# TensorE's loop over experts written out, and block counts limited to 2, 4 and 5

### What is the reference?

```python
# x: (2, 2048, 512) float32
x = x + tanh(g_xattn) * cross_attention(layernorm(x), ctx)      # 16 heads, 77 keys
h = layernorm(x).reshape(4096, 512)
logits = h @ gate_w.T + gate_b                                  # 8 experts, top 1
idx, top_prob = argmax(softmax(logits)), max(softmax(logits))
# each expert keeps its first 640 tokens
hdn  = relu(einsum('ecd,edf->ecf', buf, w1) + b1)               # 512 -> 2048
eout = einsum('ecf,efd->ecd', hdn, w2) + b2                     # 2048 -> 512
x = x + tanh(g_ffn) * eout[idx, pos] * top_prob * kept
```

### Which lines change?

Three things change. The block count of an expert is rounded up to 2, 4 or 5, and only these sizes have a written version of the units; blocks 2 and 3 of the second layer, of the results and of the scatter share one branch. TensorE's loop over pairs of experts becomes a Python loop, so all eight experts stand in its program one after the other; ScalarE, VectorE and GpSimd keep their loops. And `n` and `first` of an expert are carried over from the expert before, in place of two register loads.

```diff
+SIZES = (2, 4, 5)
...
         def for_each_size(eng, n, work):
 
-            for k in range(1, NB + 1):
+            for k in SIZES:
                 with eng.If(n == k):
                     work(k)
...
-        def per_block(eng, n, b, work):
-
-            if b == 0:
-                work(0)
-            else:
-                with eng.If(n > b):
-                    work(b)
+        def for_blocks(eng, n, work):
+
+            for less, more in zip((0,) + SIZES, SIZES):
+                if less == 0:
+                    for b in range(more):
+                        work(b)
+                else:
+                    with eng.If(n > less):
+                        for b in range(less, more):
+                            work(b)
...
-            small(dve.tensor_scalar(nb, counts, float(P), 1.0, ALU.is_gt, ALU.add))
-            for j in range(2, NB):
-                small(dve.scalar_tensor_tensor(nb, counts, float(P * j), nb, ALU.is_gt, ALU.add))
+            small(dve.tensor_scalar(nb, counts, float(P * SIZES[0]), float(SIZES[1] - SIZES[0]), ALU.is_gt, ALU.mult))
+            small(dve.scalar_tensor_tensor(nb, counts, float(P * SIZES[1]), nb, ALU.is_gt, ALU.add))
+            small(dve.tensor_scalar(nb, nb, float(SIZES[0]), None, ALU.add))
...
-            with pe.Fori(0, NE // 2) as it:
+            for it in range(NE // 2):
+                n_next, first_next = blocks_of(pe, it * 2), blocks_before(pe, it * 2)
                 for odd in range(2):
                     e = it * 2 + odd
-                    n, first = blocks_of(pe, e), blocks_before(pe, e)
-                    n_next, first_next = blocks_of(pe, e, 1), first + n
+                    n, first = n_next, first_next
+                    n_next, first_next = blocks_of(pe, e, 1), pe.snap(first + n)
...
-                        for b in range(NB):
-                            per_block(pe, n, b, down)
+                        for_blocks(pe, n, down)
```

More of the change, by code:

```diff
@@ L795, in _ @@
                                     lambda: split2((fq + 1) % 2, e * FQ + (fq + 2)))
-                    for b in range(NB):
-                        per_block(pool, n, b, scatter)
+                    for_blocks(pool, n, scatter)
             pool.wait_ge(y_scattered, blocks_before(pool, 0, NE) * 16 + LAST_ROWS)
@@ L1055, in _ @@
             first_upper(0)
[L1056 to L1064, removed]
+            first_rows(1)
+            with act.If(n0 > 2):
+                first_rows(3)
+            first_upper(1)
+            with act.If(n0 > 2):
+                first_upper(2)
+            with act.If(n0 > 4):
+                first_rows(4)
+            with act.If(n0 > 2):
+                first_upper(3)
+            with act.If(n0 > 4):
+                first_upper(4)
             def first_units(k):
@@ L1070, in _ @@
             with act.Fori(0, NE // 2) as it:
+                n_next, first_next = blocks_of(act, it * 2), blocks_before(act, it * 2)
                 for odd in range(2):
                     e = it * 2 + odd
-                    n, first = blocks_of(act, e), blocks_before(act, e)
-                    n_next, first_next = blocks_of(act, e, 1), first + n
+                    n, first = n_next, first_next
+                    n_next, first_next = blocks_of(act, e, 1), act.snap(first + n)
                     row_loads = it * 16 + 16 * (1 + odd)
@@ L1481, in first_lower @@
                                   hBT[0][0][:, :, j * P:(j + 1) * P].bitcast(F32), ALU.subtract).then_inc(hBT_ready, 1)
[L1483 to L1489, removed]
+            first_lower(0)
+            with dve.If(n0 > 2):
+                dve.wait_ge(xr_loaded[0], 16)
+                dve.tensor_scalar(first_hB[2], xr[0][:, 2, 0:D], xr[0][:, 2, C_RSTD:C_RSTD + 1],
+                                  xr[0][:, 2, C_NMR:C_NMR + 1], ALU.mult, ALU.add).then_inc(row_turned, 1)
+            first_lower(1)
+            with dve.If(n0 > 2):
+                first_lower(2)
+                first_lower(3)
+            with dve.If(n0 > 4):
+                first_lower(4)
             def first_units(k):
@@ L1495, in _ @@
             with dve.Fori(0, NE // 2) as it:
+                n_next, first_next = blocks_of(dve, it * 2), blocks_before(dve, it * 2)
                 for odd in range(2):
                     e = it * 2 + odd
-                    n, first = blocks_of(dve, e), blocks_before(dve, e)
-                    n_next, first_next = blocks_of(dve, e, 1), first + n
+                    n, first = n_next, first_next
+                    n_next, first_next = blocks_of(dve, e, 1), dve.snap(first + n)
                     for fq in range(FQ):
@@ L1532, in _ @@
                         if fq == FQ - 1:
-                            for b in range(NB):
-                                per_block(dve, n, b, result)
+                            for_blocks(dve, n, result)
                         units((2, 3))
@@ L1864, in first_turn @@
                 last.then_inc(hBT_full, 1)
-            for j in range(NB):
-                per_block(pe, n0, j, first_turn)
+            for_blocks(pe, n0, first_turn)
             pe.wait_ge(w1_ready, 1)
```

### Where does the old version spend its time?

The page is one execution under the profiler, slowest core; times in us unless marked ns, Lnnn a source line. Parts: engine busy times, 40 slices in busy tenths (PEclk is TensorE's granted clock), DMA queues, the critical chain, the costliest instruction groups (busy, mean ns, idle before and its releaser), DMA issues.

```text
span 1251.6 us, 21212 instructions
## 1 busy us (share of the span) xinstructions
PE 1119.7 (89%) x6864; PEld 1014.4 (81%) x6865; DVE 670.2 (54%) x1189; ACT 518.2 (41%) x794; POOL 471.7 (38%) x429
## 2 busy tenths in 40 slices
PE   5889999999999998399988899988899999977785
PEld 5678999999999996378777799877799889966674
DVE  5667777787877777323454433454523532253462
ACT  2455566665556654323334233244333223224331
POOL 3145666666666664311233212332221221132152
PEclk9989999999999999599988899999899999988898
DMA  8901122221112112333254311353422252234330
GB/s 320 380 16 52 68 85 85 77 91 68 63 68 83 65 59 91 106 111 101 83 207 138 131 69 69 106 194 137 138 85 86 78 183 69 69 121 139 112 126 16
DMA packets 66652, 136.03 MB, mean 109 GB/s; under 512 B 4165, under 2 KB 4433, under 8 KB 66445
## 3 DMA queue, kind: packets, MB, share of 16 engines
q1 hardware_dynamic: 60677, 120.03, 27.7%
q0 software_dynamic: 4720, 12.83, 2.7%
q10 hardware_dynamic: 1048, 0.45, 0.1%
HBM read 101.51 MB, written 34.49 MB: 109 GB/s over the span
## 4 chain that ended last, share of the span: by engine, by line
PE 82%; issue 7%; DVE 5%; ACT 3%; DMA 2%; POOL 1%; SPq 0%; DVEq 0%; ACTq 0%; POOLq 0%
PE sc L1604 12%; PE sc L1605 12%; PE sc L1606 12%; PE acc L1604 11%; PE acc L1606 11%; PE acc L1605 11%; PE tp L1626 3%; PE sc L1646 1%; DVE xr L1519 1%; PE tp L1661 1%; DMA raw_w<-in_L_xattn_Wkv_w_dram 1%; PE tp L1699 1%; PE tp L1838 1%; ACT ctxTh L903 1%; PE tp L1605 1%
## 5 line engine op out<-in xcount | busy, mean ns | idle before, releaser
L1034 ACT ACTIVATE hid<-sc,b1T 128x320 f32<-128x320 f32 (+2 forms) x176 | 91.8, 523 | 411.9 <-PE sc L1606 352.6
L776 POOL TENSOR_TENSOR W20l<-raw_w,W20h 128x2048 fp32r<-128x2048 f32 x16 | 76.7, 4793 | 263.8 <-ACT W20h L855 263.8
L776 POOL TENSOR_TENSOR W21l<-raw_w,W21h 128x2048 fp32r<-128x2048 f32 x16 | 77.5, 4844 | 247.1 <-ACT W21h L855 247.1
L1469 DVE CAST hidT1h<-hid 128x256 fp32r<-128x256 f32 (+2 forms) x64 | 35.4, 553 | 207.2 <-ACT hid L1034 204.4
L1469 DVE CAST hidT0h<-hid 128x256 fp32r<-128x256 f32 (+2 forms) x64 | 28.7, 448 | 115.0 <-ACT hid L1034 112.9
L646 POOL TENSOR_TENSOR s<-s,mx 128x1232 f32<-128x1232 f32 x32 | 72.3, 2262 | 40.5 <-DVE mx L1250 40.4
L1604 PE MATMUL sc<-hBT0l,W11h 128*128 128x320 f32 (+2 forms) x192 | 65.7, 342 | 21.5 <-issue 21.5
L655 POOL TENSOR_TENSOR s<-s,rden 128x1232 f32<-128x1232 f32 x32 | 72.0, 2252 | 28.7 <-DVE rden L1299 28.7
L1604 PE MATMUL acc<-xnTl,WqTh 128*128 128x256 f32 x256 | 74.8, 292 | 3.3 <-DVE xnTl L1307 3.3
L1604 PE MATMUL sc<-hBT0l,W10h 128*128 128x320 f32 (+2 forms) x192 | 65.1, 339 | 12.6 <-issue 11.9
L1606 PE MATMUL acc<-xnTh,WqTh 128*128 128x256 f32 x256 | 72.4, 283 | 0.0
(11 more groups left out here) (279 smaller groups left out, 3713.5 us busy)
## 6 DMA issues: line engine op xcount, KB each, us to landing
raw_w<-in_L_ffn_w_dram SPq DMA_DIRECT2D x64, 1024.0 KB, 5.1
dispatched_rows<-row SPq DMA_DIRECT2D x1, 10320.0 KB, 40.7
xr<-dispatched_rows SPq DMA_DIRECT2D x7, 1290.0 KB, 8.3
x_in<-in_x_dram SPq DMA_DIRECT2D x16, 512.0 KB, 4.9
row<-in_x_dram SPq DMA_DIRECT2D x16, 512.0 KB, 3.7
out_dram<-row SPq DMA_DIRECT2D x16, 512.0 KB, 2.8
raw_w<-in_L_xattn_Wkv_w_dram SPq DMA_DIRECT2D x2, 1024.0 KB, 13.1
b2b<-in_L_ffn_b_dram SPq DMA_DIRECT2D x8, 256.0 KB, 4.3
```

The costliest lines, as they stand in the source:

```text
L776: pool.tensor_tensor(W2[i][1][:, :, :], raw2[i][:, :, :], W2[i][0][:, :, :].bitcast(F32), ALU.subtract).then_inc(w2_ready, 1)
L1034: act.activation(dst, up_out(j, k, h), ACT.Relu, bias=b1T[:, bass.ds(col + j, 1)]).then_inc(hid_made, 2 // parts_of(k))
L1469: dve.tensor_copy(hi, hid_of(j, k)).then_inc(hid_hi, 1)
```

### How long did it take before?

| what | value |
|---|---|
| three runs, median (lowest to highest) | 1247.69 us (1238.03 to 1249.26) |
| the profiled execution, its span | 1253.28 us, 1251.6 us |
| TensorE busy, mean granted clock | 1119.7 us (89%), 0.954 |
| VectorE, ScalarE, GpSimd busy | 670.2, 518.2, 471.7 us |
| instruction queues | 125 packets, 2.05 MB; 82 packets, 0.67 MB |
| hidden activations, first to last start | 537.6 to 1231.5 us |

### What was predicted before the run?

The prediction took the expert half, 537 to 1232 us, as bound by TensorE. Its terms 15 + 24 + 10 = 49 us took 1247.7 to about 1199; it predicted 1200 us, 1178 to 1230 in 8 of 10 cases.

### Did it help?

Run time went down by 4.9%.

The kernel takes 1187.45 us (median of four runs, 1183.16 to 1187.48) against 1245.99 us before (four runs, 1238.03 to 1249.26): a ratio of 0.9506, 95% interval 0.9475 to 0.9536, or 58.5 us less. The profiled executions stand further apart than the medians, 1251.6 us and 1185.5 us of span, since the one before was among its slower ones.

What follows compares the result with a forecast made beforehand.

Steps and rivals of the forecast that it cites:

- The rounding adds no arithmetic: Expert half: hidden-layer activations show only three widths, of five, two and four blocks, and these are the sizes kept.
- TensorE's waits for its own instructions are what can go: Expert half from 640 us on: TensorE waits 51.5 us for nothing but its own instructions, which the change can remove.
- The loop's three returns: TensorE's loop in the expert half: returns of 5.0, some 3 and 7.2 us, about 15, absent from written-out code.
- the other 36 us: Expert half: gaps from late streaming and skipped versions; with 28% less code two thirds, 24 us, were expected to go.
- The half-rate matmuls: Matmuls after long gaps, granted clock 0.83 to 0.92 in stages with gaps: shortfall about 25 us, 10 taken back.
- Nothing new would end the waits: Expert half: the sum 15 + 24 + 10 holds no term for new waits on other engines.
- The other side: Expert half: no gap goes, each of eight experts gains another of 2.3 us, 1266 us; slower by over 1% 0.04.

### Why was the prediction right, and where its terms were off?

The main cause: before the change, TensorE's instructions came late. In an expert of two blocks most of what is written is skipped, and TensorE, which runs the little that is used quickly, often stood in front of code that was not there yet. Its waits for nothing but its own instructions fell from 57.6 to 1.5 us, and the matmuls, run at the lower clock less often, were busy 27.4 us less. That what is skipped on TensorE makes the loss is shown from both sides. With TensorE's expert code written for exactly the block counts of these inputs, nothing skipped, the kernel took 1189.2 us, as the change does (1187.5) and 58 below the original. With two versions that never run put back into the changed kernel, on TensorE alone, it took 1213.4 us. That most of this loss is late code, and not the steady price of the branches, rests on the trace: put over TensorE's gaps, branches of more than 0.5 us rose there from 5.3 to 18.0 us, shorter ones from 0.7 to 4.2 us.

- *The rounding adds no arithmetic, TensorE's waits for its own instructions are what can go.* Right. The matmul count stayed at 6864, and these waits fell from 57.6 to 1.5 us.
- *The loop's three returns cost 15 us.* About right. The prediction took the middle one as some 3 us; its gap was 5.03 us, so before the change the three were 17.3 us (5.03, 5.03 and 7.22; the middle one below). With three sizes and the loop kept, three waits of 14.1 us in all were left, and the time was 1197.2 us, 10 above the change. Not all of a return is late code: behind its branch stood 2.3 us of register loads and their arithmetic (705.60 to 707.95 us at the first). With five sizes the loop cost more than its returns: written out, the kernel gained 43 us (1205.4), with one return left 25 us (1222.5), and issue waits were 57.6, 32.4 and 15.3 us with three, one and no return. So a return seems to cost more than its own gap; how was not shown.

```profile
892.29 0.63 PE L1604 MATMUL sc<-hBT0l,W11h 128*128 128x320 f32 x1 [5.03 <-issue]
```

- *Two thirds of the other 36 us go with 28% less code.* Too low: practically all went. Three sizes with the loop kept left only 2.3 us outside the returns. The loss is not in proportion to the code.
- *The half-rate matmuls give 10 us back.* Too low by more than half: busy time fell by 27.4 us for the same matmuls. Before, a gap of 5.03 us was followed by 6.5 us at a granted clock of 0.56, close to the lower level of 1.2 GHz, and another of 4.80 us by 6.7 us at 0.55. From 538 us on, the trace shows TensorE at 1.2 GHz for 66.9 us before the change and for 15.4 us after it; half of the difference, 25.7 us, is an estimate of what the clock cost, close to the fall in busy time. The end of the second gap, then the two stretches (length, busy us and count by engine, granted clock):

```profile
682.31 0.63 PE L1604 MATMUL sc<-hBT0l,W10h 128*128 128x320 f32 x1 [4.80 <-issue]
...
682.30:689.00 6.70, 6.69 (x27) 6.69 (x28) 0.00 (x0) 0.58 (x2) 0.00 (x0) 0.55 0.17 61
...
709.90:716.40 6.50, 6.50 (x27) 6.50 (x28) 0.00 (x0) 0.53 (x2) 0.00 (x0) 0.56 0.92 292
```

- *Nothing new would end the waits.* This term was missing from the sum: waits for ScalarE and VectorE rose by 17.0 us, from 11.6 to 28.6. It took back about half of the 34.5 us by which the profiles put the waits for issue (56.1 us gone, 39 forecast) and the clock (27.4, 10 forecast) above their terms. That 48 us were forecast and 58.5 measured, so near to each other, is in part luck: errors of opposite sign.
- *The other side: all gaps stay, as new code must always be fetched.* It fell. Written-out code that is used is no burden: with nothing skipped, TensorE ran eight experts of straight code with no wait for issue.
- The carried registers, the part that the prediction left out, measured 3 us alone (1244.3 us, ratio 0.9975, 0.9957 to 0.9992).

The two parts are not additive: 43 us for the written-out loop alone, 51 us for three sizes alone, 58.5 us for both. Each removes most of the one loss, and at about 1188 us nearly all that is left is TensorE's own work and gaps put down to other engines. One of the new waits of the changed kernel, in its timeline (start us, us, instruction, idle us before it and its releaser):

```profile
1086.63 4.53 POOL L780 TENSOR_TENSOR W21l<-raw_w,W21h 128x2048 fp32r<-128x2048 f32 x1 [7.87 <-ACT W21h L858]
1086.76 6.55 DVE L1237 TENSOR_TENSOR W10l<-raw_w,W10h 128x2048 fp32r<-128x2048 f32 x1
...
1093.36 0.58 PE L1615 MATMUL sc<-hBT0l,W10h 128*128 128x256 f32 x1 [5.08 <-DVE W10l L1237]
```

VectorE's weight split took 6.55 us there in place of its usual 2.29, while GpSimd's split of equal size ran, and TensorE waited 5.08 us for it. Whether the one slowed the other was not tested.

What stays open: the written-out kernel with five sizes everywhere took 1205.4 us and the changed one with five sizes on TensorE 1213.4 us, though TensorE's code is nearly the same and the second has less on the other engines. The waits for issue were 15.3 and 25.1 us, so again instructions came late; why more of them did was not explained. It may depend on where in the program a skip and its target stand, which no run tested.

### What carries over to other kernels?

Where an engine chooses among written versions, count what it must skip against how long it runs in between: here a short stage behind a long skip waited for its instructions, and the waits also cost clock. Fewer versions and straight code are two ways to one gain, so their prices don't add. Before a second such change, look for the floor: generate the code for the known sizes once, and see what the kernel then waits for.

### What did the runs show of the hardware?

- A branch on TensorE's queue took 0.2 us in the median, but up to 4.8 us; during one of these, from 676.53 to 681.31 us, TensorE ran out of matmuls and a packet of the instruction queue was under way from 678.90 to 679.89 us. Branches of ScalarE and VectorE stayed under 0.1 us in the same execution. Two versions that are never run cost about 25 us together.
- In the written-out kernel with five sizes the first instruction queue moved 115 packets, and 49 once TensorE's program alone was rid of skips: code that is skipped is moved too.
- The Trainium skill, page "Runtime: NRT & Kernel Launch", section "Instruction fetch mechanics", says that instructions are fetched in order in 16 KiB blocks, and that a taken branch whose target isn't in the window waits for a fetch. The traces agree: 125 packets carried 2.05 MB, 16.4 KB each, and single branches took 4.8 us. It also says that the crossing of a block is mostly hidden; in a two-block expert before the change it was not, if that is what the 2.33 us inside a run of equal matmuls was; a packet of the instruction queue ran from 649.53 to 650.64 us, and the gap from 649.74 to 652.07.
- A gap of about 5 us was paid for again behind it: the 6.5 us at a clock of 0.56 are an estimated 2.9 us of lost time (6.5 x 0.44).
